# The next group's basis ahead of the sums over targets, and the second u copied behind the messages, in a graph network's edge stage

## The edit

In ScalarE's program the copy of the second u of the next group moves from behind the third tile of counts to behind the second copy of messages. In TensorE's program the spread of the first half's basis moves from the start of a group's body into the body of the group before, between the fifth pair of counts and the first half of the sums; the first group's spread is done ahead of the loop.

```diff
@@ ScalarE
                     if not last:
                         take_u(nt, nq, 0)
                     empty(t, q, 2)
-                    if not last:
-                        take_u(nt, nq, 1)
                     if not first:
                         take_turned(g - 1, 1 - q, 0)
                     empty(t, q, 3)
                     if not first:
                         take_turned(g - 1, 1 - q, 1)
+                    if not last:
+                        take_u(nt, nq, 1)
                     for n in range(4, UP):
                         empty(t, q, n)
@@ TensorE
                 for h in range(2):
                     join(0, 0, h)
+                spread(0, 0, 0)
 
                 def body(t, q, first=False, last=False):
                     g = 2 * t + q
                     nt, nq = (t, 1) if q == 0 else (t + 1, 0)
                     early = isinstance(t, int) and t == 0
-                    spread(t, q, 0)
                     for k in range(4):
@@
                     if not first:
                         turn(g - 1, 1 - q, 1)
                     count(t, q, 4)
+                    if not last:
+                        spread(nt, nq, 0)
                     if not first:
                         add_up(g - 1, 1 - q, 0)
                     count(t, q, 5)
```

## The computation

```python
h = relu(layernorm(x))
p1 = tanh(h @ pp_W1 + pp_b1) @ pp_W2 + pp_b2
inter = concatenate([p1[src], p1[dst]], axis=-1) @ pi_W1 + pi_b1
inter = ((inter @ pi_W2 + pi_b2) @ pi_W3).reshape(E, 64, 8)
i1 = einsum("ecb,eb->ec", inter, edge_attr_8)          # 8 basis values of each edge
i1 = tanh(i1 @ ii_W1 + ii_b1) @ ii_W2 + ii_b2
x = x + segment_sum(i1, dst)
```

## The kernel as it stood

| | before |
|---|---|
| time, median of 3 | 7304.93 us |
| profiled execution, its own time | 7312.65 us |
| its span | 7311.0 us |
| TensorE busy in the span | 6601.8 us (90%) |
| VectorE busy | 2894.7 us (40%) |
| ScalarE busy | 1514.6 us (21%) |
| GpSimd busy | 1869.1 us (26%) |

### One profiled run, no edit

The page is one execution under the profiler, slowest core; times in us unless marked ns, Lnnn a source line. Parts: engine busy times, 40 slices in busy tenths (PEclk is TensorE's granted clock), DMA queues, the critical chain, the costliest instruction groups (busy, mean ns, idle before and its releaser), DMA issues.

```text
span 7311.0 us, 119774 instructions
## 1 busy us (share of the span) xinstructions
PE 6601.8 (90%) x37036; PEld 3534.8 (48%) x37036; DVE 2894.7 (40%) x4694; ACT 1514.6 (21%) x2894; POOL 1869.1 (26%) x1651
## 2 busy tenths in 40 slices
PE   2588888888888888877999999999999999999998
PEld 1344444444444444444555555555555555555554
DVE  6577777777777777754000000121000000111000
ACT  2444444444444444420000000000000000000000
POOL 4166666666666666620000000000000000000000
PEclk9699999999999999988999999999999999999999
DMA  4333333333333333335887778877888888888776
GB/s 153 85 113 115 115 113 116 113 113 117 113 117 114 115 115 112 117 89 201 279 278 271 271 278 278 280 267 277 293 288 291 297 286 292 295 286 291 269 261 221
DMA packets 752005, 1479.81 MB, mean 202 GB/s; under 512 B 111458, under 2 KB 142882, under 8 KB 751394
## 3 DMA queue, kind: packets, MB, share of 16 engines
q1 hardware_dynamic: 698704, 1370.07, 54.6%
q0 software_dynamic: 52096, 108.11, 5.7%
q10 hardware_dynamic: 1106, 0.26, 0.0%
HBM read 1297.90 MB, written 180.36 MB: 202 GB/s over the span
## 4 chain that ended last, share of the span: by engine, by line
PE 54%; DVE 0%; SPq 0%; issue 0%; DMA 0%; DVEq 0%; ACT 0%
PE ps_a L1519 50%; PE ps_t L1563 1%; PE ps_t L1562 1%; PE ps_t L1565 1%; PE ps_t L1531 1%; PE ps_t L1546 0%; PE ps_t L1567 0%; PE ps_t L1547 0%; SPq L1249 0%; DVE sq L118 0%; DVE tmp L1387 0%; DVE h L111 0%; DVE sq L107 0%; DVE xc L106 0%; DVE small L108 0%
## 5 line engine op out<-in xcount | busy, mean ns | idle before, releaser
L1519 PE MATMUL ps_a<-ring,table 128*128 128x448 fp8e4 x19208 | 3656.1, 353 | 42.8 <-DVE table L119 42.8
L1519 PEld LDWEIGHTS ps_a<-ring,table 128*128 128x128 f16 x19208 | 1881.7, 98 | 1793.2 <-DVE table L119 44.3
L679 POOL DMA_INDIRECT gathered<-u_source,plan x1568 | 1769.7, 1129 | 1266.0 <-PE ps_u L880 682.4
L1317 POOL COPY hst<-h 128x896 f32 x28 | 26.3, 938 | 3925.4 <-PE ps_t L1531 2464.1
L707 ACT CAST unit<-ps_c 128x490 uint16<-128x490 f32 x1176 | 674.8, 574 | 1111.2 <-PE ps_c L865 1110.8
L807 DVE TENSOR_TENSOR x_sb<-ps_b,u 128x2048 f32<-128x2048 f32 x294 | 673.8, 2292 | 506.6 <-PE ps_b L891 506.6
L902 PE MATMUL ps_m<-x_sb,M_sb 128*64 128x512 f32 x2352 | 801.5, 612 | 0.0
L1343 ACT ACTIVATE agg<-ps_a 128x448 f32<-128x448 f32 x196 | 106.6, 544 | 2911.1 <-PE ps_a L1519 2911.1
L798 DVE TENSOR_SCALAR cell_hot<-iota_n,cell,worth 128x246 f16<-128x246 f16 x2548 | 699.0, 347 | 0.0
L865 PE MATMUL ps_c<-cell_hot,lane_hot 128*128 128x246 f16 x2548 | 593.0, 283 | 18.8 <-ACT unit L707 3.0
L1464 DVE TENSOR_TENSOR hb<-ps_t,inv 128x448 f32<-128x448 f32 x42 | 26.2, 625 | 1449.0 <-PE ps_t L1565 1449.0
(11 more groups left out here) (212 smaller groups left out, 3753.8 us busy)
## 6 DMA issues: line engine op xcount, KB each, us to landing
ring<-counts SPq DMA_DIRECT2D x392, 1792.0 KB, 6.9
ring<-counts SPq DMA_DIRECT2D x196, 1904.0 KB, 7.2
counts<-unit SPq DMA_DIRECT2D x196, 784.0 KB, 3.7
dst_all<-targets_in_ring SPq DMA_DIRECT2D x197, 256.0 KB
gathered<-u_source,plan POOLq DMA_INDIRECT x1568, 3.1
window<-u_target SPq DMA_DIRECT2D x394, 32.0 KB
shared<-in_basisT SPq DMA_DIRECT2D x4, 1584.0 KB, 9.2
u_source<-shared SPq DMA_DIRECT2D x7, 896.0 KB
```

Source lines behind the costliest of these rows:

```text
L679: pool.indirect_dma_start(gathered[q][:, i, :], None, Us, bass.IndirectOffsetOnAxis(ap=T["plan"][:, at:at + 1], axis=0)).then_inc(S[f"rows ...
L1519: last = mm(ps_a[:, b, 0:BC].rearrange("p (u c) -> p u c", u=BU), table[n % 2][:, k, :], cells, start=(k == 0), stop=(k == TILES - 1))
```

## Timing with the edit

Faster: a run takes 3.9% less time than it did.

| | before | after |
|---|---|---|
| time, median | 7305.68 us | 7031.05 us (7020.19 to 7040.44) |
| ratio to before, 95% interval | | 0.9613 [0.9595, 0.9632] |
| profiled span | 7311.0 us | 7031.5 us |
| granted clock over the span | 0.961 | 0.981 |

The kernel became 275 us, 3.9%, faster. The page's slices after: the edge stage ends about a slice earlier, and PE reads 9 through it where it read 8 before.

The account below looks back on a forecast made before the run. It took TensorE's edge-stage cycle, with its 1.84 us wait per group, as the bound: 1.84 less 0.8, about 1.0 us, times 194 groups is some 200 us; 7305 less 200 is 7105 us, 8 in 10 between 7040 and 7190.

Parts of the forecast that it names:

- TensorE's wait for ScalarE's copy of the second u: Edge stage, before the second transpose of messages: 1.84 us a group idle, 249.9 us in 136 times, which the change removes.
- What is given back: TensorE, before lanes 10 and 11, arrives 0.4 to 0.8 us a group early for cells ready 2.9 us behind VectorE's product.
- The chain of 13.6 us against 14.6 us: Edge stage, one group's path through lanes, products, second spread and VectorE's product: 13.6 us after the change, 14.6 us before.
- Net: 1.84 less 0.8, about 1.0 us a group, times 194 groups is some 200 us: Edge stage: wait removed less the wait for cells, 1.0 us a group, taking 7305 us to 7105 us.
- the clock's term: Edge stage: the forecast sum holds no gain or loss from TensorE's granted clock, 0.95 before the change.
- The way to the other side: Edge stage: spread holds TensorE until VectorE's late product, denser TensorE gets under 0.95 clock; about 7400 us; slower: chance 0.03.
- alone adds no work: TensorE's spread of the next basis, about 1.0 us, only leaves its place between the last lanes and the next products.
- falls as well: VectorE's wait for the spread before its first product, 1.98 us at 2028.18, was claimed to go too.

## Review

### Why the prediction was wrong: right on the order, silent on the clock

The main cause of the measured outcome, stated outright: the change shortens the cycle of a group from 14.74 to 13.29 us in two parts. About 0.95 us is order: TensorE's idle wait of 1.84 us in front of the second transpose went, and 0.52 us of waiting for VectorE's cells and 0.34 us for ScalarE's emptying came back. About 0.5 us is clock. With the order of before and only spare matmuls in that wait the kernel took 7212.0 us (ratio 0.9858), with the stage's granted clock at 1.00 instead of 0.95 and the period at 14.25 us. Of the 3.9% gained, 1.4% is therefore the clock, and the remaining 2.5%, some 180 us, the order.

With ScalarE's move alone the kernel took 7265.9 us, with the spread's alone 7339.8 us, with both 7031.1 us (before: 7306 to 7317 us). In groups that meet no half clock, ScalarE's move takes 0.02 us from the 14.25 us, the spread's 0.32 us, and both together 0.96 us: most of the gain in order needs the two at once.

- That TensorE's wait for ScalarE's copy of the second u is the cost that the change removes: right. It is 249.9 us in 2,000 us before, and absent after.
- What is given back, 0.4 to 0.8 us a group waiting for lanes 10 and 11: right, 0.52 us measured. The cells come 2.94 us behind the product (2.9 forecast). The 0.34 us for ScalarE's emptying was not foreseen; that the sum took 0.8 us off and 0.86 us in all came back is partly luck.
- The chain of 13.6 us against 14.6 us: the difference of 1.0 us was right (14.25 to 13.29 at full clock), both ends were about 0.3 us too high. I had read the way from lanes 10 and 11 to the next products, 2.1 us, from a group at the end of the loop's body; the trace after has 1.60 us (2008.47 to 2010.07) and 1.98 us by turns.
- "Net: 1.84 less 0.8, about 1.0 us a group, times 194 groups is some 200 us": this is the step that failed. It prices only the order, which was near (0.96 us), and leaves the granted clock at the 0.95 of before: the clock's term is put at nothing without a reason. The clock came up to 1.00 and added about 0.5 us a group, some 100 us, so 7031 us fell below the lower bound of 7040 us. The row with 0.95 was in front of me, a dip could be seen 1.5 us behind the very wait that goes, and half of the sums during it took 1.91 us instead of 1.03 us.
- The way to the other side, a denser TensorE that is granted less of its clock, had the sign wrong: here the denser program was granted more, in each run that took the idle wait away or filled it.
- That the spread's move "alone adds no work", and only takes the spread from between the last lanes and the next products: true, but it mattered in a way I only half saw. Without it ScalarE's move ends in a wait of 1.41 us for the cells, with the spread's 0.95 us still behind it. The spread gained mostly by standing inside that wait, and partly, 0.27 to 0.32 us a group, by letting TensorE pack the same work closer, for a reason that stays open.
- That VectorE's wait of 2 us for the spread before its first product "falls as well": it did, but it was never the gate. With the spread moved alone it was gone too (no first product waits there), and the kernel got no faster; the full-clock groups put at most 0.32 us on it.

### What to carry to other kernels

Where two engines' chains arrive almost together, test a reordering whole: here the halves change the time by -0.7% and +0.35%, and the two together by -3.9%. The time of a half can mislead as well: the half that came out slower had gained in order and lost more to the clock. After finding the wait that goes, look for the wait that will end last in its place, and move the work that needs neither into it; here reordering three small cells on VectorE brought another 2.2% (6869.6 against 7031.1 us). And when a stage's granted clock is below 1.00 with short idle waits in each turn, price the clock too. Two readings gave the same 14.25 us here: spare matmuls inside the wait, on the old order, and those groups of the old trace that meet no half clock.

### What the hardware showed that was not expected

In the kernel before, TensorE waits 1.84 us once in 14.74 us, and its clock falls to half again and again (0.95 on average, about 100 us in all). Spare work in the wait, which left 0.72 us of it idle, brought 1.00 over the 1,800 us. The idle time does not settle the clock by itself: with the same wait of 1.84 us in front of the transpose but the spread moved, and TensorE idle for 2.02 us a group in all against 2.08 us, the clock was 0.91 instead of 0.95. With a wait of 1.41 us later in the group it was 0.98. No run here tells why.

The order in which TensorE gets the same matmuls changed how long it took for them with no other engine in the way: 3.58 us with the spread's four ahead of the sums, 3.80 us with them behind, both at full clock.
